# A two-layer decoder kernel: the first half of the second ternary matrix gets a buffer of its own

## The diff under test

The first four of the eight 128-row blocks of the second ternary matrix get a buffer of their own, `f_w2_first` (512 KB). A new load, `lw2a`, fills it; it waits for the `w2` of the batch before. `lw2` now loads only the last four blocks, into the upper half of `cross_w`, under the same wait as before. `w2` waits for both loads and reads its weights from the two places; its matmuls and their order within a group are the same. The costs in the plan are altered for `lw2` (3.0 to 1.6), and the numbers in `LEANS` are new, so the merged order of the engines' work may differ.

```diff
-    add(60, "lw2", SYNC, 3.0, [("w1", NF0 // 2 - 1)])
+    add(44, "lw2a", SYNC, 1.6, [Far("cross", "w2", 1), Far("setup", ("ts", 1), 0)])
+    add(60, "lw2", SYNC, 1.6, [("w1", NF0 // 2 - 1)])
     add(62.4, "gelu", SCALAR, 4.5, [("hx", NF0 // 2 - 1)])
-    add(66, "w2", PE, 6.9, ["gelu", "lw2"], psum=(1, "xb"))
+    add(66, "w2", PE, 6.9, ["gelu", "lw2", "lw2a"], psum=(1, "xb"))
...
-    "perceiver": Lean(387, {PE: 0.01, DVE: -0.27, SCALAR: -0.02, POOL: 2.92}),
-    "causal": Lean(228, {PE: -0.08, DVE: -0.05, SCALAR: 0.14, POOL: 10.67}),
-    "cross": Lean(150, {PE: -0.25, DVE: -0.02, SCALAR: -0.35, POOL: 4.82}),
-    "scan": Lean(-9, {PE: 0.07, DVE: 0.72, SCALAR: 0.8, POOL: 6.98}),
-    "front": Lean(-37, {PE: -1, DVE: -0.49, SCALAR: 6.0, POOL: 15.79}),
-    "keys": Lean(554, {PE: 20.92, DVE: -1, SCALAR: 2.28, POOL: 12.78}),
-    "setup": Lean(-204, {PE: 22.36, DVE: 0.25, SCALAR: 7.1, POOL: 14.51}),
-    "ahead": Lean(2790, {PE: 19.28, DVE: 50.06, SCALAR: 18.62, POOL: 40.33}),
+    "perceiver": Lean(387, {PE: 0.01, DVE: -0.29, SCALAR: -0.02, POOL: -0.1}),
+    "causal": Lean(228, {PE: -0.08, DVE: -0.01, SCALAR: 0.14, POOL: 11.79}),
+    "cross": Lean(150, {PE: -0.25, DVE: -0.04, SCALAR: -0.35, POOL: 4.83}),
+    "scan": Lean(-11, {PE: 0.07, DVE: 0.73, SCALAR: 0.8, POOL: 6.31}),
+    "front": Lean(-37, {PE: -1, DVE: -0.47, SCALAR: 5.98, POOL: 15.97}),
+    "keys": Lean(544, {PE: 19.83, DVE: -1, SCALAR: 2.2, POOL: 13.3}),
+    "setup": Lean(-224, {PE: 23.79, DVE: -0.47, SCALAR: 8.64, POOL: 16.19}),
+    "ahead": Lean(2801, {PE: 19.29, DVE: 49.13, SCALAR: 18.61, POOL: 42.79}),
...
-        W["f_w2"] = cross_w[:]
+        f_w2 = sb(ph1, "f_w2_first", [P, NF0 // 2, D])[:], cross_w[:, NF0 // 2:]
...
-                rows_out(e, C, b, "w2", bank_of(C, b, "w2"), hidden, NF0, W["f_w2"])
+                g.wait_ge(*w2_first_load.at(b + 1))
+                for t in range(NT):
+                    for c in range(NF0):
+                        m = e.matmul(bank_of(C, b, "w2")[:, t * D:(t + 1) * D], hidden[:, c, t * P:(t + 1) * P], f_w2[c // (NF0 // 2)][:, c % (NF0 // 2), :],
+                                     start=c == 0, stop=c == NF0 - 1)
+                m.then_inc(*C.inc(b, "w2"))
...
-                e.dma_start(W["f_w2"], w2_dram).then_inc(*w2_load.inc())
+                e.dma_start(f_w2[1], w2_dram[:, NF0 // 2:]).then_inc(*w2_load.inc())
+            elif s == "lw2a":
+                g.wait_ge(*ternary_store.at(2))
+                if b:
+                    g.wait_ge(*C.done(b - 1, "w2"))
+                e.dma_start(f_w2[0], w2_dram[:, 0:NF0 // 2]).then_inc(*w2_first_load.inc())
```

More of the change, by code:

```diff
@@ L624, in decoder_kernel @@
             "cross_load", "w1_load", "w2_load", "wo_load"))
+        w2_first_load = loads("w2_first_load")
         x_load, a_weight_load, x_weight_load = ([loads(f"{n}{i}") for i in range(2)] for n in (
```

## What the kernel has to compute

```python
def _ternary(w):
    scale = jnp.maximum(jnp.mean(jnp.abs(w)), 1e-08)
    w_t = jnp.clip(jnp.round(w / scale), -1.0, 1.0)
    return w + jax.lax.stop_gradient(w_t - w)
h = jnp.einsum('bsd,fd->bsf', x, _ternary(W1)) + b1      # W1 is 1024 x 256
h = jax.nn.gelu(h, approximate=False)
out = jnp.einsum('bsf,df->bsd', h, _ternary(W2)) + b2    # W2 is 256 x 1024
...
x = _layernorm(x + _L0_xattn_ref(x, ctx_1024, ...), axis=-1)
x = _layernorm(x + _L0_ffn_ref(x, L0_ffn_W1, L0_ffn_b1, L0_ffn_W2, L0_ffn_b2), axis=-1)
```

## Where the time went without the edit

| what | before |
|---|---|
| median of three runs | 3658.48 us |
| the profiled execution: its own time, its span | 3660.19 us, 3658.4 us |
| busy share PE, DVE, ACT, POOL | 89%, 70%, 62%, 51% |
| PE busy from 1000 to 2000 us | 916.89 us |
| DMA share from 1000 to 2000 us | 0.23 |
| mean granted TensorE clock | 0.961 |
| idle of TensorE before L1045, ended by the DMA of the second matrix | 41.0 us, 19 times |
| load of the second matrix (L1432, 1024 KB) to landing, 16 times | 4.7 to 4.9 us, median 4.8 |
| load of `x_in` (256 KB) to landing | 2.7 us |
| distance of two batches (`w2` starts at 1534.45 and 1722.19) | 187.7 us |

### Profiler output for the unedited kernel

How to read it: one execution, slowest core, us unless ns; L and a number is a source line. 1 busy time by engine, 2 the same in 40 slices (tenths; PEclk the granted TensorE clock), 3 DMA queues, 4 the chain that set the end, 5 groups by cost and what they waited for, 6 DMA issues and landing times.

```text
span 3658.4 us, 54074 instructions
## 1 busy us (share of the span) xinstructions
PE 3251.0 (89%) x20076; PEld 2461.6 (67%) x20076; DVE 2546.1 (70%) x3650; ACT 2251.8 (62%) x5005; POOL 1865.6 (51%) x1928
## 2 busy tenths in 40 slices
PE   5888899989899999999999999998988989779879
PEld 4666677777677777777777777777776767554338
DVE  6887676777777777777777777777867643314885
ACT  4656666757575757676767675757575745335851
POOL 4447565656564656564747464656565542210221
PEclk8899999999999999999999999999999999989989
DMA  5432222121222222222222222222121222210002
GB/s 184 110 98 79 66 61 77 53 84 57 82 58 82 59 78 63 73 66 70 68 64 74 67 74 67 70 62 79 60 72 61 85 75 71 75 61 1 0 0 84
DMA packets 343469, 253.42 MB, mean 69 GB/s; under 512 B 32552, under 2 KB 334840, under 8 KB 338600
## 3 DMA queue, kind: packets, MB, share of 16 engines
q1 hardware_dynamic: 338760, 249.13, 22.8%
q10 hardware_dynamic: 4448, 0.84, 0.1%
HBM read 220.09 MB, written 29.80 MB: 68 GB/s over the span
## 4 chain that ended last, share of the span: by engine, by line
PE 65%; DVE 12%; ACT 9%; POOL 9%; issue 4%; DMA 1%; ACTq 0%; SPq 0%; POOLq 0%; DVEq 0%
PE banks L1045 9%; PE banks L1474 6%; PE banks L1142 5%; PE banks L1975 4%; PE banks L1505 4%; PE banks L1515 3%; PE banks L1120 3%; PE banks L858 3%; PE banks L1491 3%; PE banks L1477 3%; PE banks L1145 2%; PE banks L1158 2%; PE banks L1180 2%; PE banks L1984 2%; POOL a_attn L1405 2%
## 5 line engine op out<-in xcount | busy, mean ns | idle before, releaser
L1001 DVE TENSOR_TENSOR_SCAN states<-decay,states 128x1024 f32<-128x1024 f32 x256 | 605.7, 2371 | 30.1 <-ACT decay L1015 29.6
L1030 POOL TENSOR_TENSOR y_sum<-y_sum,states 128x512 f32<-128x512 f32 x256 | 325.9, 1273 | 350.7 <-DVE states L1005 347.2
L1612 POOL TENSOR_SCALAR x_attn<-x_attn,x_stat 128x333 f32<-128x333 f32 x512 | 280.9, 562 | 434.7 <-DVE x_stat L1549 434.7
L1015 ACT ACTIVATE decay<-dtT,a_neg 128x255 f32<-128x255 f32 x1024 | 442.5, 502 | 50.8 <-DVE states L1001 50.7
L995 DVE TENSOR_TENSOR states<-uT,banks 128x1024 f32<-128x1024 f32 x256 | 310.6, 1216 | 144.9 <-POOL y_sum L1032 132.1
L1405 POOL TENSOR_SCALAR a_attn<-a_attn,a_stat 128x128 f32<-128x128 f32 (+1 forms) x512 | 345.3, 692 | 65.1 <-DVE a_stat L1275 65.1
L1545 DVE TENSOR_REDUCE x_stat<-banks 128x2 f32<-128x666 f32 x256 | 216.7, 847 | 218.6 <-PE banks L1497 217.2
L1005 DVE TENSOR_TENSOR states<-states,banks 128x1024 f32<-128x1024 f32 x256 | 304.7, 1204 | 54.6 <-PE banks L982 54.6
L1032 POOL TENSOR_TENSOR y_sum<-y_sum,states 128x512 f32<-128x512 f32 x256 | 325.7, 1272 | 20.1
L1595 ACT ACTIVATE x_attn<-banks 128x768 f32<-128x768 f32 x256 | 207.1, 809 | 156.3 <-PE banks L1505 156.0
L1587 ACT ACTIVATE x_attn<-banks,x_stat 128x333 f32<-128x333 f32 x512 | 270.1, 539 | 3.8 <-DVE x_stat L1545 3.8
(11 more groups left out here) (258 smaller groups left out, 7440.4 us busy)
## 6 DMA issues: line engine op xcount, KB each, us to landing
cross_w<-w_ternary SPq DMA_DIRECT2D x32, 1024.0 KB, 4.8
x_weight<-p_wk SPq DMA_DIRECT2D x136, 128.0 KB, 2.5
x_weight<-p_wv SPq DMA_DIRECT2D x136, 128.0 KB, 2.4
a_weight<-a_wq_scaled SPq DMA_DIRECT2D x128, 128.0 KB, 2.5
a_weight<-a_wk SPq DMA_DIRECT2D x128, 128.0 KB, 2.5
a_weight<-a_wv SPq DMA_DIRECT2D x128, 128.0 KB, 2.4
x_weight<-p_wq_scaled SPq DMA_DIRECT2D x128, 128.0 KB, 2.5
wo<-a_wo SPq DMA_DIRECT2D x16, 1024.0 KB, 5.9
```

Source lines behind the costliest of these rows:

```text
L1001: e.tensor_tensor_scan(f, d, f, 0.0, ALU.mult, ALU.add).then_inc(*S.inc(b, s))
L1015: m = e.activation(decay[c // 2][:, c % 2, q, 1:T], dtT[b % 2][:, c, 1:T], ACT.Exp, scale=a_neg[:, c, 2 * n + q:2 * n + q + 1])
L1030: e.tensor_tensor(part_of, part_of, state[i][:, :, 0, :], ALU.add).then_inc(*S.inc(b, ("acc", n, i, 0)))
```

## A guess before measuring

TensorE, busy nine tenths of the span, was taken to set the pace. From 3658.5 us, 19 us of certain savings gave 3639, 69 us with the clock up 3590; weighted, 3620 us, between 3588 and 3648.

## On the chip

Change in run time: -0.2%.

The kernel after takes 3651.76 us (median of 17 runs), the kernel before, run beside it, 3659.49 us: 7.7 us less, ratio 0.998 with a 95% interval from 0.9973 to 0.9988. I had forecast 3620 us. The profiled execution of after spans 3648.4 us at a mean granted clock of 0.964 (before: 3658.4 us, 0.961). Two executions further down, one with the new order alone (4149.27 us) and one with the early load in the outer batches (3945.3 us), ran in a slower state at a granted clock of 0.77 and 0.828: the ratios leave them out, the medians do not, and would be 3661.96 and 3652.02 us without them.

What follows compares the result with a forecast made beforehand.

Steps and rivals of the forecast that it cites:

- TensorE stands at `w2` once a batch, and the DMA of the matrix sets the end of the wait: At the second ternary product, 1.35 us of TensorE's gap lie behind GELU's end and are set by the matrix load.
- GELU becomes the last wait: Ahead of `w2`, the halved load lands before GELU ends, saving about 1.2 us in each of 16 batches, 19 us.
- 512 KB land in about 3.4 us: The halved load issued behind `w1` lands near 1532.4, before GELU ends; one megabyte takes 4.8 us, 256 KB 2.7 us.
- The clock falls behind the gap and may stay up with a shorter one: In `w2`'s 32 matmuls, full clock would save 3.1 us a batch, 50 us in 16; chance a little over one half.
- The extra transfer costs nothing: No cost on the path: DMA engines are a quarter busy and the first half has a whole batch to arrive.
- the new order might lose 2 us a batch: Other work ahead of a chain link loses over 2 us each batch, clock falling as before: 3675 us; slower given 0.10.

## Review

### Why the prediction was wrong

The main cause of the small outcome: the load of the second ternary matrix was not the last thing that its product, `w2`, waited for in batches 1 to 13 of sixteen. There `w2` waited for its PSUM bank (the part of TensorE's result memory that it writes), which VectorE frees when it has read it for a product of the scan. In batch 7 of the kernel before, that product ended at 1534.30 and `w2` started at 1534.45, while the load had landed at about 1529.0 + 4.8 = 1533.8; after the change the load lands 1.6 us before the bank is free, `w2` still starts 5.56 us after the issue of the load (5.45 before), and the batches stay 187.73 us apart. That the bank held `w2` is shown by freeing it 2.7 us earlier: the one load alone then sets the start, 4.86 us after its issue, and with the split it is GELU, at 4.17 us; these kernels took 3645.96 and 3634.66 us against 3657.7 us. What can be told from noise of the gain of 7.7 us comes from the early load in the outer batches: with the first half loaded ahead only in batches 0, 1, 14 and 15 the kernel took 3652.77 us against 3658.87 us (ratio 0.9981, 0.9972 to 0.999), with it only in batches 2 to 13 it took 3655.74 us (0.9995, 0.9986 to 1.0003), and the new order alone took 3662.0 us against 3657.7 us (1.0008, 0.9999 to 1.0017).

The steps of the prediction, each first as it was made:

- TensorE stands at `w2` once a batch, and the DMA of the matrix sets the end of the wait: this is the step that failed. The gap is there; its releaser was read wrongly. I took it from the row of the weight load, which names the DMA. The matmul's row in the same timeline names VectorE's product. The sum of my own numbers had a hole as well: the load was down at 1533.8 and the start was at 1534.42, so 0.6 us were left that the load could not explain.
- GELU becomes the last wait, and 1.2 us are saved in each of 16 batches, 19 us. GELU does become last where the bank is free: with the scan's broadcast moved ahead so that the bank is freed 2.7 us earlier, and the split, `w2` starts 0.10 us after GELU's end. As the change stands, `w2` starts earlier in batches 0, 14 and 15 alone, by 0.63, 0.63 and 0.70 us against the issue of its load: 2.0 us in place of 19. In batch 0 GELU is then last; in 14 and 15 the idle time ahead of `w2`, 0.46 and 0.62 us before, is gone. Batch 1 waits for VectorE as the middle ones do.
- 512 KB land in about 3.4 us, from 4.8 us for one megabyte and 2.7 us for the 256 KB of `x_in` (whose median in the profile is 2.8 us). Measured 3.7. It does not matter, as 3.7 is still before GELU's end at 4.07 us after the issue.
- The clock falls behind the gap and may stay up with a shorter one, 3.1 us in each of 16 batches, 50 us. In the steady batches the gap did not get shorter and the matmuls of `w2` take 9.99 us in place of 10.05. The term was too large in any case. In batches 0, 1, 14 and 15 of the kernel before, `w2` takes 7.14 to 7.17 us, so only the twelve middle batches had anything to gain, 12 x 2.9 = 35 us. And with the bank freed earlier and the split, which cuts the idle time from 2.32 to 1.04 us, `w2` takes 7.15 and 8.77 us in turn, 2.1 us a batch less than before on average, while a product some 34 us later takes 2.77 and 3.16 us in place of 1.90; that kernel gained only 23 us in all.
- The extra transfer costs nothing. It cost nothing that can be seen in the time. `w2` starts 0.11 us later behind the same bank, with one more wait ahead of it; the distance of the batches did not follow.
- On the other side, the new order might lose 2 us a batch. It does not: alone it gives a ratio of 1.0008 (0.9999 to 1.0017), and its batches stay 187.73 us apart.

How 2.0 us of earlier starts become 6 to 8 us is shown in part. Of the six kernels that leave the scan's broadcast in its place, the three with an early load in batch 14 let the next batch follow after 174.3 to 174.4 us, the three without after 176.7 to 177.0 us: 0.63 us are the start of `w2`, and 1.69 us are 32 matmuls of another product that take 7.17 us in place of 8.86 us because the clock does not fall there. Batch 0, this distance and batch 15 make 0.63 + 2.6 + 0.70 = 3.9 us. Another 3.3 us of the difference between the traces lie between the loads of batches 13 and 14, 180.65 us before and 177.37 us after, at a mean granted clock of 0.96 and 0.98. They are not shown to be the early load's: with the new order alone the distance is 177.35 us too. What is left is of the size by which runs of one kernel differ (3654.7 to 3663.1 us for the kernel before) and stays open.

The rule behind the missed wait is on a page too. The Trainium skill, "PSUM — Partial Sum Buffer", section "PSUM bank collisions raise a hardware error", wants the semaphore that guards PSUM to be kept by bank and not by address. The program does so, and in its trace `w2` starts 0.15 us after the end of the last read of its bank; what happens without this wait, no run here shows.

### What to carry to other kernels

Before a load is taken off a path, work out for every wait of that instruction (data, weights, bank) when it ended, and compare the last one with the start. In the traces here `w2` starts 0.04 us behind the landing of its load, 0.10 us behind GELU and 0.15 us behind the read of its bank (0.26 us in the kernel with one more wait); 0.6 us left over meant that the wait was another. Read the releaser on the matmul's row as well as on the weight load's, and count the waits by batch: in the profile before the change the matmuls of `w2` waited for the DMA 3 times and for this VectorE product 12 times. If a second wait ends later than the one that you remove, as the bank did by 0.5 us here, remove both or expect nothing.

### What the runs showed of the hardware that I had not expected

- The granted clock does not depend on the last gap alone. With 1.03 to 1.05 us of idle time ahead of `w2` in every batch, and the same work, the clock is at full speed in one batch and falls in the next. Rows by stretch of the kernel with the broadcast moved ahead and the split (stretch, us, busy us and count of PE, PEld, DVE, ACT and POOL, granted clock, DMA share, GB/s), batch 7 and then batch 8:

```profile
1523.50:1532.00 8.50, 7.49 (x36) 6.39 (x38) 4.94 (x5) 8.44 (x17) 4.58 (x5) 1.00 0.00 0
1708.60:1713.60 5.00, 3.95 (x12) 3.25 (x12) 2.05 (x3) 4.97 (x10) 4.11 (x5) 0.66 0.00 0
```

  The Trainium skill, "TensorE: Matmul & The Clock Gate", section "What's actually happening", says that activity releases the throttle and that the monitor does not start anew with a kernel, so that the moment of a change depends on where the work falls. That fits these two rows; no run here tells it from other reasons.
- A start 0.63 us earlier of one product went with 1.69 us less in another product 135 us later, through the clock, in six kernels with nearly the same order of work up to there. In two kernels whose middle batches run otherwise it was the other way round: 7.17 us without the early load and 8.86 us with it.
- A shorter gap moved a part of the clock's fall instead of ending it: where `w2` got faster, eight matmuls of another product some 34 us later went from 1.90 us at a granted clock of 1.00 to 2.77 and 3.16 us at 0.69 and 0.57.
- From batch 6 to 13 the distance of the batches stayed at 187.72 to 187.75 us in the kernel before, the kernel after and both kernels with the early load in some batches, although `w2` starts 0.11 us later in three of them.
- Halving the load from 1024 to 512 KB took its time to landing from 4.8 to 3.7 us (3.6 us in other runs), a quarter less and not half. The Trainium skill, "DMA: Bandwidth & Descriptors", section "Anatomy of one DMA — SWDGE (gpsimd) path", gives, for DMAs that GpSimd issues, a fixed part of about 2.0 us and a part that grows with the bytes. That would be 3.2 us for the half, an estimate from that page for another issuing engine; here SyncE issues the load, and the trace has 3.7.
